# Output projection of a linear-attention and mixture-of-experts block: from float32 to float32r high and low parts on row tiles

### What does this kernel compute?

```python
def _cosformer(x, Wq, bq, Wk, bk, Wv, bv, Wo, bo):
    ...
    Qp = jax.nn.relu(Q)
    Kp = jax.nn.relu(K)
    ...
    def step(carry, inp):
        S_cos, S_sin, z_cos, z_sin = carry
        qc, qs, kc, ks_, v = inp
        S_cos = S_cos + kc[..., :, None] * v[..., None, :]
        S_sin = S_sin + ks_[..., :, None] * v[..., None, :]
        z_cos = z_cos + kc
        z_sin = z_sin + ks_
        num = jnp.einsum('bhi,bhij->bhj', qc, S_cos) + jnp.einsum('bhi,bhij->bhj', qs, S_sin)
        den = jnp.sum(qc * z_cos + qs * z_sin, axis=-1)
        den = jnp.maximum(den, 1e-06)[..., None]
        return ((S_cos, S_sin, z_cos, z_sin), num / den)
    _, out = jax.lax.scan(step, (S0, S0, z0, z0), (Qc, Qs, Kc, Ks, Vt))
    out = jnp.moveaxis(out, 0, 1).reshape(Bsz, Tlen, H * dh)
    return out @ Wo + bo
...
x = x + _L0_attn_ref(_layernorm(x, axis=-1), ...)
x = x + _L0_ffn_ref(_layernorm(x, axis=-1), ...)
```

### Which lines change?

The projection's weights and its input are each kept as two float32r parts. Wo is loaded into a buffer that is borrowed from the routing rows; ScalarE writes its high part and VectorE the difference, once, in the first stage. For each chunk ScalarE's copy out of PSUM now writes the high part of the turned result, and VectorE subtracts it from the same PSUM bank to write the low part (`out_low`, two instructions for each chunk). The projection runs for two chunks at a time. It has 96 matmuls for a pair of chunks: 8 head pairs, 3 products (high by high, high by low, low by high), 2 row tiles of 64 rows, each with 128 weight columns and 128 moving columns; the two row tiles add up into two different banks, so the residual is now two additions on VectorE for a pair of chunks, one after the other. In the last chunk the update of the state, which no later chunk reads, is left out, with the transposes of K and the scaled V that only it used. Banks, waits and the places of the transposes, the projection, the next stage's transposes of x and the last routing unit are moved to fit, and the last routing unit starts one expert block later. The buffers of two expert weight blocks, of the expert row copies and of one bias move into the memory that attention frees.

```diff
@@ -52,6 +52,12 @@
 PAIRS = GROUPS // 2
+STATES = NS * GROUPS - NG
+
+
+def last_chunk(i, c):
+
+    return i == NS - 1 and c == SC - 1
 
@@ -59,9 +65,9 @@
 
-OT_AT, WO_AT, YT_AT, GATE_AT = 3, 5, 11, 14
-
-STATS_AFTER, NORM_AFTER, NORMED_AFTER, BEST_AFTER = 1, 2, 3, 6
+OT_AT, WO_AT, YT_AT, GATE_AT = 4, 7, 12, 15
+
+LOW_AFTER, STATS_AFTER, NORM_AFTER, NORMED_AFTER, BEST_AFTER = 1, 3, 3, 4, 6
 
...
@@ -96,6 +102,11 @@
     return 5 + 2 * r if c == 0 else 6 + r
+
+
+def turned_bank(c):
+
+    return 0 if c == SC - 2 else 6
 
@@ -125,7 +136,7 @@
         x_sb = sb("x_sb", [P, NC, D])
-        wo_sb = sb("wo_sb", [P, NP, D])
+        wo = sb("wo", [P, 2, NP, D], F32R)
         gate_sb = sb("gate_sb", [P, E])
@@ -155,13 +166,14 @@
         on = sb("on", [P, 2, H, DH])
-        oT = sb("oT", [P, 2, NP, P])
+        oT = sb("oT", [P, 2, 2, NP, P], F32R)
 
         mv2 = sb("mv2", [P, SC, 2])
         st62 = sb("st62", [P, SC, 6])
         rstd2 = sb("rstd2", [P, SC])
         veps2 = sb("veps2", [P, SC])
         yr = sb("yr", [P, 2, SC, ROW])
+        wo_in = yr[:].rearrange("p k c w -> p (k c w)")[:, 0:NP * D].rearrange("p (b n) -> p b n", n=D)
         yT = sb("yT", [P, ST])
...
@@ -212,10 +221,13 @@
         w2_sb = sb("w2_sb", [P, E, F])
+        w1b = [sb(f"w1b{k}", [P, F]) for k in range(2)]
+        b2_all = sb("b2_all", [P, E, D])
+        xb = sb("xb", [P, XR, P])
         w1b += [sb(f"w1b{k}", [P, F]) for k in range(2, WR)]
+        yb += [sb(f"yb{k}", [P, ROW]) for k in range(3, YR)]
         zin = sb("zin", [P, 2, NC, D])
         hT = sb("hT", [P, 2, FB, P])
-        yb += [sb(f"yb{k}", [P, ROW]) for k in range(3, YR)]
         z = sb("z", [P, ZR, D])
...
@@ -562,15 +578,23 @@
 
+            def wo_high(half):
+
+                act.wait_ge(c_in, 16 * 3)
+                act.activation(wo[:, 0, half * 4:half * 4 + 4, :], wo_in[:, half * 4:half * 4 + 4, :], ACT.Copy
+                               ).then_inc(wo_ok, 1)
+
             def turn_out(i, c):
 
                 for half in range(2):
                     act.wait_ge(oT_ps, i * 2 * SC + 2 * c + half + 1)
-                    act.activation(oT[:, c % 2, :, half * HT:half * HT + HT],
-                                   ps[:, 6 + half, :].rearrange("p (a b) -> p a b", b=HT), ACT.Copy
+                    act.activation(oT[:, c % 2, 0, :, half * HT:half * HT + HT],
+                                   ps[:, turned_bank(c) + half, :].rearrange("p (a b) -> p a b", b=HT), ACT.Copy
                                    ).then_inc(oT_ok, 1)
 
             def keys(i, c):
+                if last_chunk(i, c):
+                    return
                 for r in range(2):
...
@@ -637,9 +663,11 @@
                                        ).then_inc(tri_ok, 1)
-                    if n == GROUPS - 5 and i + 1 < NS:
-                        x_turned(i + 1)
+                    if i == 0 and n in (0, 2):
+                        wo_high(n // 2)
                 turn_out(i, SC - 2)
+                if i + 1 < NS:
+                    x_turned(i + 1)
 
...
@@ -752,6 +781,8 @@
                         low_half(0, 3)
+                    if tail and m == LOW_AFTER:
+                        out_low(i - 1, SC - 1)
                     if tail and m == STATS_AFTER:
@@ -779,8 +810,9 @@
                 ob = ps[:, 2 + 2 * (n % 2):4 + 2 * (n % 2), 0:CS]
-                dve.tensor_tensor(state[:, 2 * g:2 * g + 2, :], ps[:, 2 + 2 * (n % 2):4 + 2 * (n % 2), 2 * CS:3 * CS],
-                                  state[:, 2 * g:2 * g + 2, :], ALU.add).then_inc(st_ok, 1)
+                if not last_chunk(i, c):
+                    dve.tensor_tensor(state[:, 2 * g:2 * g + 2, :], ps[:, 2 + 2 * (n % 2):4 + 2 * (n % 2), 2 * CS:3 * CS],
+                                      state[:, 2 * g:2 * g + 2, :], ALU.add).then_inc(st_ok, 1)
                 taker = tcs[:, c % 2, g * GH:(g + 1) * GH, :].rearrange("p (r b) v -> p r (b v)", r=2)
@@ -794,16 +826,34 @@
 
-            def residual(i, c, count=1):
-                dve.wait_ge(wo_ps, i * SC + c + count)
-                tile = acc[:, i * SC + c:i * SC + c + count, :]
-                dve.tensor_tensor(tile, ps[:, 7, 0:count * D].rearrange("p (c d) -> p c d", d=D), tile, ALU.add
-                                  ).then_inc(x2_ok, count)
+            def wo_low(half):
+
+                dve.wait_ge(wo_ok, half + 1)
+                dve.tensor_tensor(wo[:, 1, half * 4:half * 4 + 4, :], wo_in[:, half * 4:half * 4 + 4, :],
+                                  f32(wo[:, 0, half * 4:half * 4 + 4, :]), ALU.subtract).then_inc(wol_ok, 1)
+
+            def out_low(i, c):
+
+                for half in range(2):
+                    dve.wait_ge(oT_ok, i * 2 * SC + 2 * c + half + 1)
+                    dve.tensor_tensor(oT[:, c % 2, 1, :, half * HT:half * HT + HT],
+                                      ps[:, turned_bank(c) + half, :].rearrange("p (a b) -> p a b", b=HT),
+                                      f32(oT[:, c % 2, 0, :, half * HT:half * HT + HT]), ALU.subtract
+                                      ).then_inc(oTl_ok, 1)
+
+            def residual(i, c):
+                dve.wait_ge(wo_ps, i * 2 + c // 2 + 1)
+                tile = acc[:, i * SC + c:i * SC + c + 2, :]
+                dve.tensor_tensor(tile, ps[:, 7, 0:2 * D].rearrange("p (c d) -> p c d", d=D), tile, ALU.add
+                                  ).then_inc(side_ok, 1)
+                dve.wait_ge(side_ok, i * 2 + c // 2 + 1)
+                dve.tensor_tensor(tile, ps[:, 6, 0:2 * D].rearrange("p (c d) -> p c d", d=D), tile, ALU.add
+                                  ).then_inc(x2_ok, 2)
 
             def norm2_stats(u):
                 i, cs = UNITS[u]
                 if cs[-1] == SC - 1:
-                    residual(i, SC - 1)
+                    residual(i, SC - 2)
                 dve.wait_ge(x2_ok, i * SC + cs[-1] + 1)
@@ -923,21 +973,20 @@
                 taken(i, GROUPS - 1)
-                residual(i, SC - 2)
 
             def attention(i, tail):
                 for p in range(1, PAIRS):
-                    if p % 2 == 1 and p > 4:
-                        if p == 5:
-                            dve.wait_ge(x2_open, i + 1)
-                        if i == NS - 1:
-                            residual(i, p // 2 - 2)
-                        elif p == 7:
-                            residual(i, 0, 2)
+                    if p == 7:
+                        dve.wait_ge(x2_open, i + 1)
+                        residual(i, 0)
                     masked(i, p)
-                    if i == 0 and p in (3, 4, 5):
-                        norm1_stats(p - 2)
-                    if i == 0 and p == 6:
+                    if p in (4, 6):
+                        out_low(i, p // 2 - 2)
+                    if i == 0 and p in (1, 2):
+                        wo_low(p - 1)
+                    if i == 0 and p in (3, 5, 7):
+                        norm1_stats(p // 2)
+                    if i == 0 and p == 5:
                         dve.tensor_copy(cnt[:], small[:, 40:48]).then_inc(cnt_ok, 1)
@@ -958,8 +1007,9 @@
                         shares(i - 1)
-                    if p == 6 and i + 1 < NS:
-                        x_low(i + 1)
+                out_low(i, SC - 2)
+                if i + 1 < NS:
+                    x_low(i + 1)
 
...
@@ -1104,6 +1156,9 @@
                 def block(j):
+                    if tail and j == 0:
+                        pe.wait_ge(oT_ok, (i - 1) * 2 * SC + 2 * (SC - 1))
+                        pe.wait_ge(oTl_ok, (i - 1) * 2 * SC + 2 * (SC - 1))
                     if j >= 4:
@@ -1136,7 +1191,7 @@
                     if tail and j == WO_AT:
-                        project(i - 1, SC - 1)
+                        project(i - 1, SC - 2)
                     if tail and j == YT_AT:
@@ -1203,17 +1258,21 @@
                     pe.wait_ge(v_rot, i * V_JOBS + 2 * c + 2)
-                    pe.wait_ge(v_sin, i * V_JOBS + 2 * c + 2)
-                    pe.wait_ge(kn_ok, i * K_JOBS + 2 * c + 2)
                     pe.wait_ge(vone, i + 1)
+                    if not last_chunk(i, c):
+                        pe.wait_ge(v_sin, i * V_JOBS + 2 * c + 2)
+                        pe.wait_ge(kn_ok, i * K_JOBS + 2 * c + 2)
                 for q in range(2):
                     for r in range(2):
                         for t in (64, 0):
-                            mm(ps[t:t + 64, 2 + 2 * (n % 2) + r, q * VW:q * VW + VW],
+                            last = mm(ps[t:t + 64, 2 + 2 * (n % 2) + r, q * VW:q * VW + VW],
                                am[:, n // 2 % 2, r, (2 * g + q) % (PH // 2), t:t + 64],
                                vcs[:, c, g * GH + 2 * r + q, 0, :],
                                start=(opening and q == 0), stop=True, skip_group_check=True)
 
+                if last_chunk(i, c):
+                    last.then_inc(o_ps, 1)
+                    return
                 for q in range(2):
@@ -1227,31 +1286,39 @@
```

(135 more changed lines are left out.)

### What does the profiler show before the change?

How to read it: one execution, slowest core, us unless ns; L and a number is a source line. 1 busy time by engine, 2 the same in 40 slices (tenths; PEclk the granted TensorE clock), 3 DMA queues, 4 the chain that set the end, 5 groups by cost and what they waited for, 6 DMA issues and landing times.

```text
span 359.5 us, 11462 instructions
## 1 busy us (share of the span) xinstructions
PE 337.2 (94%) x4375; PEld 306.9 (85%) x4375; DVE 220.3 (61%) x710; ACT 174.9 (49%) x401; POOL 130.0 (36%) x130
## 2 busy tenths in 40 slices
PE   7999999999999999999999999999989999999910
PEld 6788999888999988889998889999889899999910
DVE  4758985466766546786644568756766554555415
ACT  3885442478344147844414784432345556655600
POOL 4000833210187321017832020645137576455430
PEclk9999999999999999999999999999999999999985
DMA  7963332430001000000100006200556677776129
GB/s 244 303 255 138 145 141 80 177 131 27 9 27 50 17 2 2 0 13 26 44 16 11 0 2 177 77 26 28 162 175 187 176 218 222 191 219 195 35 71 280
DMA packets 32790, 38.67 MB, mean 108 GB/s; under 512 B 4156, under 2 KB 25041, under 8 KB 31713
## 3 DMA queue, kind: packets, MB, share of 16 engines
q1 hardware_dynamic: 26992, 31.76, 28.2%
q0 software_dynamic: 2272, 4.46, 3.6%
q10 hardware_dynamic: 3472, 1.71, 1.6%
HBM read 22.91 MB, written 15.47 MB: 107 GB/s over the span
## 4 chain that ended last, share of the span: by engine, by line
PE 85%; DVE 6%; DMA 4%; issue 2%; ACT 1%; DVEq 1%; SPq 1%; POOLq 0%; POOL 0%; ACTq 0%
PE ps L1212 9%; PE ps L1163 9%; PE ps L1393 9%; PE ps L1409 9%; PE ps L1254 8%; PE ps L1190 8%; PE ps L1219 8%; PE ps L1079 6%; PE ps L1081 6%; PE ps L1080 6%; PE ps L1172 2%; DMA zin<-zbuf 2%; PE ps L1244 2%; DMA ident<-c_ident 1%; PE ps L1380 1%
## 5 line engine op out<-in xcount | busy, mean ns | idle before, releaser
L666 ACT ACTIVATE hT<-ps,b1t 128x128 f32<-128x128 f32 x156 | 44.5, 369 | 36.9 <-PE ps L1393 36.9
L445 POOL TENSOR_TENSOR on<-tcs,rden 128x1024 f32<-128x1024 f32 x16 | 30.4, 1903 | 80.4 <-DVE rden L795 80.4
L487 POOL DMA_INDIRECT ybuf<-yr,slot x32 | 31.7, 992 | 67.4 <-DVE yr L867 32.3
L623 ACT ACTIVATE os<-ps 128x260 f32<-128x260 f32 x64 | 24.8, 388 | 58.6 <-PE ps L1219 58.6
L782 DVE TENSOR_TENSOR state<-ps,state 128x260 f32<-128x260 f32 x64 | 27.3, 427 | 37.9 <-ACT os L623 36.0
L528 POOL DMA_INDIRECT zbuf<-z,tokens x39 | 38.4, 983 | 25.8 <-DVE z L1020 20.4
L1212 PE MATMUL ps<-vcs,am 128*64 128x65 f32 x1024 | 42.2, 225 | 0.0
L1409 PE MATMUL ps<-w_sb,hT 128*128 x312 | 41.7, 277 | 0.3 <-DVE zs L1016 0.2
L1393 PE MATMUL ps<-xb,w1b 128*128 128x128 f32 x312 | 41.9, 278 | 0.0
L772 DVE TENSOR_TENSOR am<-ps,pair 128x1024 f32<-128x1024 f32 x32 | 38.7, 1208 | 3.6 <-PE ps L1163 2.9
L1212 PEld LDWEIGHTS ps<-vcs,am 128*64 128x64 f32 x1024 | 36.8, 137 | 3.9 <-issue 0.2
(11 more groups left out here) (126 smaller groups left out, 568.8 us busy)
## 6 DMA issues: line engine op xcount, KB each, us to landing
w1b<-in_L_ffn_w SPq DMA_DIRECT2D x39, 256.0 KB, 3.1
ybuf<-blank SPq DMA_DIRECT2D x8, 1152.0 KB, 4.7
yb<-ybuf SPq DMA_DIRECT2D x39, 72.0 KB, 2.7
w_sb<-in_L_ffn_w SPq DMA_DIRECT2D x8, 256.0 KB, 4.4
x_sb<-in_L_attn_x SPq DMA_DIRECT2D x4, 256.0 KB, 5.2
pair<-c_pair SPq DMA_DIRECT2D x16, 64.0 KB, 2.3
zin<-zbuf SPq DMA_DIRECT2D x4, 256.0 KB, 4.7
zin<-zbuf ACTq DMA_DIRECT2D x4, 256.0 KB, 5.2
```

Source lines behind the costliest of these rows:

```text
L445: pool.tensor_tensor(on[:, c % 2, :, :], tcs[:, c % 2, :, 0:DH], rden[:, c % 2, :, None].broadcast_to([P, H, DH]), ALU.mult).then_inc(on_o ...
L487: pool.indirect_dma_start(ybuf, bass.IndirectOffsetOnAxis(ap=slot[:, k, c:c + 1], axis=0), yr[:, k, c, :], None).then_inc(y_out[u], 16)
L666: act.activation(hT[:, b % 2, f, :], ps[:, b % 2 * 2 + f // 2, f % 2 * P:f % 2 * P + P], ACT.Gelu, bias=b1t[:, b % XR, f:f + 1]).then_inc( ...
```

### What were the times without the change?

| | before |
|---|---|
| median of 3 runs | 362.04 us (361.75 to 362.86) |
| the profiled execution | 361.32 us, its span 359.5 us |
| busy, share of the span | PE 94%, PEld 85%, DVE 61%, ACT 49%, POOL 36% |
| mean granted TensorE clock | 0.983 of full speed |
| chain that ended last | PE 85%, DVE 6%, DMA 4%, issue 2%, ACT 1% |
| the projection's share of that chain | 8% |
| PE's waits over 1 us in total | 1.8 us at the start for a memset, 1.5 us for the copy of expert rows |

### What was predicted before the run?

The prediction took TensorE, busy in 94% of the span, as the bound: 362 + 15 (projection) - 2.3 (state update) + 1 (waits), about 375 us. It put the likeliest case at 374 us, range 356 to 383 us.

### Did it help?

The edit cost 6.2% of the run time.

The changed kernel takes 384.69 us (median of 6 runs, 382.53 to 386.39), the kernel before 361.98 us (median of 6 runs, 360.99 to 362.86). The ratio is 1.0615, with a 95% interval of 1.0587 to 1.0643: slower by 22.7 us. The profiled span grows from 359.5 to 382.8 us, by 23.3 us. The forecast was 374 us, within 356 to 383 us: the direction came, the size didn't, and 384.69 us lies above the range.

The account below looks back on a forecast made before the run.

Parts of the forecast that it names:

- The rival: In the projection: load doesn't bind on row tiles, 0.031 us a record, 3.0 us a pair, about 354 us; faster: chance 0.25.
- the weight load: In the projection: short float32r matmuls follow each other at 0.11 us, taken as bound by loading 128 weight columns.
- most of it hides: On VectorE: 32 new subtractions, 22 us at a share of 61%, would mostly run hidden behind other work.
- 1 us of waiting: In the projection and next masks: occasional waits behind VectorE's subtractions, put at 1 us in all.
- Leaving out the last chunk's state update: In the last chunk: gives back four groups of eight records at 0.45 us and 16 transposes at 0.49 us, 2.3 us.
- projection term (15 us): In the projection: 96 records at 0.059 us make 5.7 us a pair against 3.77 us, 15 us more over eight pairs.
- its gain: In the last chunk: 2.3 us saved by leaving out the state update and its transposes.
- its second pace of 0.055 us a record: In the projection: somewhat better overlap of the row tiles, 0.055 us a record, giving 372 us for the kernel.
- Its term for waits and order (1 us): On the path: 1 us for projection and masks waiting behind VectorE; the last routing unit's order costs nothing.

### Why the direction was right and the size wrong

**The main cause: the new projection holds TensorE longer.** The forecast said that 96 matmuls for two chunks, at the pace of the state products on row tiles, would take 5.7 us instead of 3.77 us, and that this would cost 15 us over the kernel. Measured, the chain gives 5.50 us for a pair of chunks, 8 x 5.5 = 44.1 us in all. Before, the chain gives 3.77 us for the two chunks that went together in each of the first three stages, and 1.78 to 2.06 us for each of the ten that went alone: 30.5 us in all. The difference is 13.6 us, over half of the 23.3 us by which the profiled span grew. A record is shorter (0.057 us against 0.118 us), but there are three times as many: a float32 matmul has two, the three products of high and low parts on two row tiles have six. Two float32r records on row tiles of 64 rows take 0.115 us together, about as long as one float32 record on all 128 rows, so what is left is three products against two records.

**The rival, that records on row tiles would go at the 0.031 us of the tiled transposes, is out.** It would have made a pair of chunks 3.0 us. The measured 0.057 us lies beside the 0.059 us of the state products. What sets this pace was argued from the weight load: three full-array float32r matmuls of 16 moving columns (the forecast wrote 8 to 32) followed each other at 0.11 us before, and half of that, for two row tiles that overlap, is 0.055 us. The traces agree with it but don't prove it: the state products have the same load and 130 moving columns, so a cost of the moving data would look alike. Neither fewer moving or weight columns were tried, nor the three products on all 128 rows, which would be 48 records for a pair of chunks. By the Trainium skill, "TensorE: Matmul & The Clock Gate", section "LDWEIGHTS (loading the stationary operand)", the load time follows from the columns and not from the rows, as P / 1.2 ns for P columns; an estimate from that page is 107 ns for 128 columns, also for tiles of 64 rows. The trace agrees that the rows don't matter: its loads have about the same duration on 64 rows (188 ns) as on 128 rows (192 ns). The durations aren't the 107 ns of the estimate, though: the projection's loads overlap, 768 of 188 ns in 43.5 us, so a duration is not a pace.

**The step that failed: "most of it hides", for which 1 us of waiting was added, with nothing for the new order of the work.** The forecast looked at how long VectorE's new subtractions are and at its share of the whole span. Their length it had right: the 32 of the chunks take 20.5 us, forecast 22 us. But PE's new waits are 7.5 us: 4.8 us for VectorE in the fronts of three stages, 2.0 us before the gate matmuls ahead of the expert blocks, and 0.7 us more for the masks (1.3 against 0.6 us). The 4.8 us come with the order of VectorE's work. The timeline of VectorE in the front of the second stage, after (start us, us, what, then idle time before it and who ended it):

```profile
83.31 0.69 DVE L766 TENSOR_TENSOR os<-ps,bv_all 128x512 f32<-128x512 f32 x1 [6.57 <-PE ps L1133]
84.03 0.49 DVE L769 TENSOR_SCALAR vcs<-os,rot 128x512 f32<-128x512 f32 x1
84.43 0.42 DVE L847 TENSOR_TENSOR x_sb<-ps,x_sb 128x256 f32<-128x256 f32 x1
84.95 0.42 DVE L850 TENSOR_TENSOR x_sb<-ps,x_sb 128x256 f32<-128x256 f32 x1
...
85.63 0.66 DVE L860 BATCH_NORM_STATS2 st<-x_sb 128x6 f32<-128x128 f32 x3
...
86.74 0.17 DVE L871 TENSOR_SCALAR veps<-mv 128x4 f32<-128x4 f32 x1
86.85 0.69 DVE L766 TENSOR_TENSOR os<-ps,bv_all 128x512 f32<-128x512 f32 x1
87.58 0.49 DVE L769 TENSOR_SCALAR vcs<-os,rot 128x512 f32<-128x512 f32 x1
88.14 1.11 DVE L879 TENSOR_SCALAR yr<-x_sb,mv,rstd 128x128 f32<-128x128 f32 x4
```

VectorE first stands idle for 6.57 us, while PE is in the 5.5 us of the projection and gives it no values. Then both chunks' residual, in two additions one after the other (L847, L850), and all of the second norm's statistics stand between one addition of values (83.31) and the next (86.85). In this stretch PE does the following, with the waits in brackets:

```profile
87.59 0.50 PE L1131 MATMUL ps<-W,xT_hi 128*128 128x512 f32 x1 [0.84 <-DVE os L766]
89.31 0.65 PE L1327 MATMUL ps<-ident,yr 128*128 128x128 f32 x4 [0.75 <-DVE yr L879]
```

PE runs out of work 0.84 us before the late addition is done, and again 0.75 us before the normalised rows are there. Before, only one chunk's projection, of 1.78 us on the chain, stood in this stretch of the front, an addition of values came between the two halves of the statistics and another before the normalised rows, and PE didn't wait. The same pair of waits comes at 157.11 and 158.83 us and at 226.65 and 228.36 us: 3 x 1.59 = 4.8 us.

**The 2.0 us ahead of the expert blocks have another cause: the projection that filled the gap has moved away.** The gate matmuls wait for the last of attention's sums on VectorE. Before, on PE and VectorE:

```profile
257.24 0.62 PE L1219 MATMUL ps<-vcs,kn 128*64 128x130 f32 x8
257.78 2.05 PE L1254 MATMUL ps<-wo_sb,oT 128*128 128x128 f32 x16
258.67 0.47 DVE L788 SCALAR_TENSOR_TENSOR tcs<-os,rot,ps 128x260 f32<-128x260 f32 x1
259.67 0.51 PE L1267 MATMUL ps<-gate_sb,yT 128*128 128x8 f32 x4
```

The sums were done at 259.14 us, 1.36 us after PE had gone on from attention's last group to a projection at 257.78 us, and the projection of one chunk covered that. After, the projection takes two chunks at a time and this one is done together with the last chunk's, behind the gate matmuls, so nothing stands in between:

```profile
274.80 1.15 PE L1268 MATMUL ps<-vcs,am 128*64 128x65 f32 x32
277.00 0.87 DVE L820 SCALAR_TENSOR_TENSOR tcs<-os,rot,ps 128x260 f32<-128x260 f32 x2
277.93 0.61 PE L1334 MATMUL ps<-gate_sb,yT 128*128 128x8 f32 x4 [1.98 <-DVE tcs L820]
```

VectorE ends the sums 1.92 us after PE has run dry at 275.95 us. Up to 1.4 us of that is the distance that was there before and was covered; the rest goes with the expert blocks' first copies, which stand ahead of the sums on VectorE. This, too, is a reading of the timelines.

**The stages bear this out.** From the gate matmuls of one stage to those of the next, before takes 149.59 - 85.55 = 64.0 us, after 162.10 - 92.59 = 69.5 us. Of the 5.5 us, 11.0 - 7.5 = 3.5 us are the projection of four chunks and 1.6 us the two waits; the wait for a mask grows by 0.1 us.

**The next stage costs 1.6 us more than that, by the clock.** From 162.10 us to the gate matmuls at 233.20 us it takes 71.1 us. The matmuls right after the wait at 228.36 us run at a lower clock, in the windows of the kernel after (us, then busy us of PE, PEld, DVE, ACT and POOL, the granted clock, and DMA):

```profile
226.00:228.00 2.00, 0.96 (x3) 0.49 (x3) 1.89 (x6) 1.30 (x2) 1.21 (x2) 1.00 0.00 0
228.00:230.00 2.00, 1.64 (x7) 1.45 (x8) 1.39 (x4) 0.60 (x1) 0.61 (x1) 0.72 0.00 0
230.00:232.00 2.00, 2.00 (x6) 1.51 (x6) 0.00 (x0) 1.65 (x3) 0.00 (x0) 0.50 0.00 0
232.00:234.00 2.00, 2.00 (x14) 1.73 (x12) 1.18 (x2) 0.93 (x2) 0.00 (x0) 0.93 0.03 8
```

In the window before the clock fell PE was busy for 0.96 of 2 us. At 0.50, which is 1.2 GHz, the long matmuls of the front start every 0.43 us instead of every 0.23 us until it is back. The stretch from the transposes of the normalised rows to the gate takes 4.84 us here and 3.27 us in the stage before. The waits come first and the clock follows, but in the two other fronts the same waits left the clock at 1.00, so that they bring it about is argued and not shown. The other executions of the changed kernel fit a price of this size: the fastest of the six (382.53 us) has a mean granted clock of 0.983, as the profiled execution of the kernel before, and the other five (384.17 to 386.39 us) have 0.974 to 0.977.

**What the change gives back came as work, but hardly as time.** Leaving out the last chunk's state update was put at 2.3 us. The state group has 480 records instead of 512 and the transposes of K 240 instead of 256, and at the paces of the trace (0.45 us for 8 and 0.49 us for 16) these are 1.8 + 0.5 us. But the 2.0 us of waiting stand right behind. From the last chunk's scores to the end of its attention work PE took 257.78 - 249.06 = 8.7 us before; after, from those scores to the gate matmuls, it takes 277.93 - 269.39 = 8.5 us, 6.6 us of work and 2.0 us of waiting.

**The sum:** 13.6 us for the projection, 4.8, 2.0 and 0.7 us of waits, 1.6 us by the clock, less 2.3 us for the state, is 20.4 us. After the last expert block, the load of the results takes 7.79 us on the chain instead of 6.44 us, about 1.3 us more, without a cause that the traces name. Together 21.7 of the 23.3 us; 1.6 us stay unplaced. About 0.9 us more than before has passed by the first projection, which starts at 53.92 instead of 53.03 us, in a stage where VectorE also writes the low part of Wo and PE waits once, for 0.24 us, for VectorE's sums.

The forecast's projection term (15 us) was near the 13.6 us measured, and its gain was right as work. Its own terms add up to 375.7 us, not 375, and with its second pace of 0.055 us a record to about 373, not 372 us; with the measured 13.6 in place of 15 they give 374.3 us. Its term for waits and order (1 us) stands against 7.5 us of waits, or 9.1 us with the clock, for which it had no term. That is the miss. The waits' sizes are shown; that the order of the work makes them is a reading of the timelines, and moving the statistics, the transposes or the projection to other places wasn't tried.

### What carries over to other kernels?

Before replacing float32 matmuls of 128 moving columns by three float32r products, count the matmul records and multiply by the pace of a neighbour of the same tile shape: here six records at 0.057 us stood against two at 0.118 us, and 3.77 us became 5.50 us. Splitting the rows didn't lower the price: two float32r records on 64 rows took about as long as one float32 record on 128 rows. Where one engine feeds another step by step, look at what queues up on the other engine behind a long block (here residual and norm statistics between two additions), and at what a moved block used to cover (here the way of attention's last sums through VectorE): 6.8 us of waits came from such places, and the shares of busy time over the span don't show them.

### What the traces showed of the hardware that was not expected

Two waits of 0.84 and 0.75 us, 1.7 us apart on an otherwise busy TensorE, came before a fall of the granted clock to 0.50 in one of three equal places, and the matmuls there then took 1.6 us longer. In the other two places, with the same waits to a hundredth of a us, the clock stayed at 1.00. Before, with no such waits in the fronts, all stretches of 2 us up to 346 us show 1.00. The six executions of the changed kernel range over 3.9 us, those of the kernel before over 1.9 us.
